# A graph layer whose row tiles move as 128 rows or as 112 and 13, with row loads and query norms in another order

### What does this kernel compute?

```python
xn = _layernorm(x)
# graph layer, twice (relu between): softmax over the edges that enter a node
h = x @ W
e = leaky_relu((h @ a_src)[src] + (h @ a_dst)[dst], 0.2)
w = exp(e - segment_max(e, dst)[dst])
out = segment_sum(h[src] * (w / segment_sum(w, dst)[dst])[:, None], dst) + b
# mixer, 12 heads of 64
qp = exp(q @ proj - max(q @ proj)); kp = exp(k @ proj - max(k @ proj))
ctx = (qp @ (kp.T @ v)) / (qp @ sum(kp) + 1e-6)
# the whole
x = x + gnn(xn) + (ctx @ Wo + bo)
top = argmax(layernorm(x) @ Wg + bg)
x = x + expert[top](layernorm(x))    # gelu(x @ W1 + b1) @ W2 + b2
```

### What does the change do?

Loads and stores of a 125-row tile become transfers of 128 rows (scratch tensors in DRAM get 128 rows a tile) or of two parts, 112 and 13 rows. The broadcast rows `row_s`, `row_1` and `row_2` go to 128 partitions. `Wo` is loaded behind the rows of key sums and of score weights. GpSimd's reload of x2, with the W2 load behind it, waits for the second `row_s`. `norm_q` of a tile comes one turn of the loop later, and its transposes stand inside the next tile's projection. The sums of the mixer's tiles 1 and 2 follow maxima 1 and 5 instead of 3 and 9, and those of 3 to 6 stand elsewhere around the first scores. In the first stage the window keys and W2's products with its attention vectors move within VectorE's order, the gathers ahead of one norm on GpSimd, and `turn_rows` ahead of the second half of V. Its core:

```diff
-        x2_d = dram("x2_d", [N, D])
-        xa_d = dram("xa_d", [N, D])
+        x2_d = dram("x2_d", [T, P, D])
+        xa_d = dram("xa_d", [T, P, D])
...
                     if t == KEYS_AT:
-                        window_keys()
                         keep_keys()
...
-                        weights_by_vectors(W2_e, arow2, vcol, 0, vc2, (0,), range(K), ald2)
+                        weights_by_vectors(W2_e, arow2, vcol, 0, vc2, (0, 1), range(K), ald2)
...
-                    if t == 2:
-                        weights_by_vectors(W2_e, arow2, vcol, 0, vc2, (1,), range(K), ald2)
+                    if t == KEYS_AT - 1:
+                        window_keys()
...
-                sp.dma_start(row_s[:R], self.es_d.to_broadcast([R, N])).then_inc(self.row_s_ld, 16)
+                sp.dma_start(row_s, self.es_d.to_broadcast([P, N])).then_inc(self.row_s_ld, 16)
...
-                    sp.dma_start(both[:, :, cols], self.cc_d[:, cols].unsqueeze(0).to_broadcast([R, 2, cols.stop - cols.start])).then_inc(loaded, 16)
+                    sp.dma_start(both[:, :, cols], self.cc_d[:, cols].unsqueeze(0).to_broadcast([P, 2, cols.stop - cols.start])).then_inc(loaded, 16)
...
                 g1.load_row_s(sp)
-                sp.dma_start(Wo_s, Wo.rearrange("(k p) n -> p k n", p=P)).then_inc(wold, 16)
                 sp.wait_ge(ks_Tc, 1)
...
+                sp.dma_start(Wo_s, Wo.rearrange("(k p) n -> p k n", p=P)).then_inc(wold, 16)
                 sp.dma_start(b1_row, b1.partition_broadcast(P)).then_inc(b1ld, 16)
+
+                def load_x(t):
+                    if t + 1 < T:
+                        sp.dma_start(xe[t % 3], x[t * R:t * R + P, :]).then_inc(x5ld[t % 3], 16)
+                    else:
+                        for lo, hi in ROWS:
+                            sp.dma_start(xe[t % 3][lo:hi], x[t * R + lo:t * R + hi, :]).then_inc(x5ld[t % 3], 16)
...
                 pool.wait_ge(g1.y_mm, 3 * B)
+                pool.wait_ge(g2.row_s_ld, 16)
                 for b in range(B):
...
-                    pool.dma_start(x_all[:R, 2 * b:2 * b + 2, :], x2_d[2 * b * R:(2 * b + 2) * R, :].rearrange("(t p) d -> p t d", p=R)).then_inc(x2_back, 16)
+                    pool.dma_start(x_all[:, 2 * b:2 * b + 2, :], x2_d[2 * b:2 * b + 2].rearrange("t p d -> p t d")).then_inc(x2_back, 16)
...
                 shift_q(0)
-                norm_q(0)
...
+                    if t > 1:
+                        norm_q(t - 1)
                     shift_q(t)
+                    if t == 1:
+                        norm_q(0)
...
-                    if t in (3, 9):
-                        add(1 + t // 9)
+                    if t in (1, 5):
+                        add(1 + t // 5)
                 g2.shift_dve(dve)
-                for t in range(3, 6):
-                    add(t)
+                add(3)
+                add(4)
                 g2.first_score_dve(dve)
-                add(6)
+                add(5)
                 g2.att_dve(dve, 0)
-                for t in range(7, T):
+                for t in range(6, T):
                     add(t)
...
                         if quarter == 3:
                             last.then_inc(q_mm, 1)
+                        if quarter % 2:
+                            transpose_q(t - 2, a, a)
...
-                    if t <= HOOKED:
-                        for a in range(2):
-                            transpose_q(t - 1, a, a)
```

More of the change, by code:

```diff
@@ L319, in _ @@
                 rstd_of(3)
-                rstd_of(4)
                 pool.wait_ge(wins, 96)
@@ L324, in _ @@
                     nc.gpsimd.indirect_dma_start(win[h][:R], None, windows, bass.IndirectOffsetOnAxis(win_i[:R, h:h + 1], 0)).then_inc(gath[h], 16)
-                for t in range(5, T):
+                for t in range(4, T):
                     rstd_of(t)
@@ L741, in _ @@
                         nc.tensor.matmul(ps[:, 7, 500:501], ones, key_n, start=True, stop=True).then_inc(u_mm1, 1)
-                    project_half(XT[t], Wv_s, 4, 1).then_inc(v_mm, 1)
                     if t >= FOLD_AT:
@@ L750, in _ @@
                         turn_rows(WqP, t - FOLD_AT, 2)
+                    project_half(XT[t], Wv_s, 4, 1).then_inc(v_mm, 1)
                     if slots[3] is not None:
@@ L852, in load_rows @@
                 sp.wait_ge(self.cc_st, 16)
-                both = mem[:R, AT_R + N:AT_R + 3 * N].rearrange("p (n d) -> p n d", n=2)
+                both = mem[:, AT_R + N:AT_R + 3 * N].rearrange("p (n d) -> p n d", n=2)
                 first = slice(0, 2 * R)
@@ L1043, in gps_layer @@
         MIXER = {(3, 0): 0, (3, 1): 1, (4, 0): 2, (4, 1): 3, (5, 0): 4, (6, 0): 5}
-        BEST_BY, TURN_AT, SCORE_AT = 4, 5, 7
+        BEST_BY, TURN_AT, SCORE_AT, ATT_AT = 4, 5, 7, 9
         HOOKED, HOOK_BANKS = T - 2, (6, 4)
@@ L1073, in _ @@
                     store_mT(t)
-                    if t == TURN_AT - 1:
+                    if t == TURN_AT - 2:
                         g1.store_columns(sp)
@@ L1082, in _ @@
                 sp.dma_start(bb_row, b2.partition_broadcast(P)).then_inc(bold, 16)
-                sp.dma_start(xe[0][:R], x[0:R, :]).then_inc(x5ld[0], 16)
+                load_x(0)
                 for g in range(3):
@@ L1089, in _ @@
                 for u in range(1, 3):
-                    sp.dma_start(xe[u][:R], x[u * R:(u + 1) * R, :]).then_inc(x5ld[u], 16)
+                    load_x(u)
                 for t in range(3, T):
@@ L1103, in _ @@
                     sp.wait_ge(m_a, t - 2)
-                    sp.dma_start(xe[u][:R], x[t * R:(t + 1) * R, :]).then_inc(x5ld[u], 16)
+                    load_x(t)
                 sp.wait_ge(m_mm, T)
@@ L1113, in rows @@
                     if t >= 2:
-                        sp.wait_ge(x1_st[u], t // 2 * 16)
+                        sp.wait_ge(x1_st[u], t // 2 * 32)
                         sp.wait_ge(xl_rd, t - 1)
-                    sp.dma_start(x6[u][:R], xa_d[t * R:(t + 1) * R, :]).then_inc(xald[u], 16)
+                    sp.dma_start(x6[u], xa_d[t]).then_inc(xald[u], 16)
                 rows(0)
@@ L1175, in _ @@
                     extra(t, 0)
-                    for piece in pieces[2:8]:
+                    if t >= 2:
+                        keep_qT(t - 2, 0, 0)
+                    for piece in pieces[2:6]:
+                        penalty_piece(*piece)
+                    if t >= 2:
+                        keep_qT(t - 2, 1, 1)
+                    for piece in pieces[6:8]:
                         penalty_piece(*piece)
@@ L1180, in _ @@
                         penalty_piece(*piece)
-                    if t <= HOOKED:
-                        for a in range(2):
-                            keep_qT(t - 1, a, a)
                     if t == TURN_AT:
@@ L1201, in relu @@
                     act.wait_ge(o_r, b * 2 + (u + 1))
-                    act.dma_start(x2_d[(2 * b + u) * R:(2 * b + u + 1) * R, :], x2s[u][:R]).then_inc(x2_st[u], 16)
+                    act.dma_start(x2_d[2 * b + u], x2s[u]).then_inc(x2_st[u], 16)
                 g1.act_all(act, relu, keep_last_qT)
@@ L1207, in store_xa @@
                     act.wait_ge(m_b, t + 1)
-                    act.dma_start(xa_d[t * R:(t + 1) * R, :], xa[t % 4][:R]).then_inc(xa_st[t % 4], 16)
+                    act.dma_start(xa_d[t], xa[t % 4]).then_inc(xa_st[t % 4], 16)
                 act.wait_ge(es2_T, 1)
@@ L1223, in store @@
                     act.wait_ge(g2.o_rd, t + 1)
-                    act.dma_start(x1_d[t * R:(t + 1) * R, :], x6[u][:R]).then_inc(x1_st[u], 16)
+                    for lo, hi in ROWS:
+                        act.dma_start(x1_d[t * R + lo:t * R + hi, :], x6[u][lo:hi]).then_inc(x1_st[u], 16)
                     act.wait_ge(xl_rd, t + 1)
-                    act.dma_start(xl_d[t * R:(t + 1) * R, :], xl[u][:R]).then_inc(xl_st[u], 16)
+                    for lo, hi in ROWS:
+                        act.dma_start(xl_d[t * R + lo:t * R + hi, :], xl[u][lo:hi]).then_inc(xl_st[u], 16)
                 g2.act_all(act, store)
                 for u in range(2):
-                    act.wait_ge(x1_st[u], 16 * B)
-                    act.wait_ge(xl_st[u], 16 * B)
+                    act.wait_ge(x1_st[u], 32 * B)
+                    act.wait_ge(xl_st[u], 32 * B)
             @block.vector
@@ L1298, in _ @@
                         find_best(p)
+                    if t == ATT_AT:
+                        dve.wait_ge(mT_st[1], 16 * MT_GROUP.count(1))
+                        g1.att_dve(dve, 0)
+                    if t > 1:
+                        norm_q(t - 1)
                     shift_q(t)
+                    if t == 1:
+                        norm_q(0)
                     for p in now[2:]:
                         find_best(p)
[L1302 to L1305, removed]
                     while now and made < T and made <= now[-1] + 4:
@@ L1313, in _ @@
                         g1.first_score_dve(dve)
+                norm_q(T - 1)
                 def finish(b, u):
```

(4 more changed lines are left out.)

### Where does the old version spend its time?

One profiled execution on the slowest core, in us unless ns is written; L12 is line 12 of the kernel. 1 busy time (PEld: TensorE's weight loads), 2 busy tenths in 40 slices (PEclk: granted clock), 3 DMA queues, 4 the chain that ended last, 5 costly groups with the idle time before them and its releaser, 6 DMA issues. The chain is left out here.

```text
span 1063.1 us, 11174 instructions
## 1 busy us (share of the span) xinstructions
PE 965.2 (91%) x4330; PEld 677.8 (64%) x4331; DVE 521.0 (49%) x822; ACT 210.6 (20%) x349; POOL 69.2 (7%) x111
## 2 busy tenths in 40 slices
PE   7998999998599999999999496999999995699995
PEld 6665667665365677787785253678787783555553
DVE  3778756633686863435313164256657525122322
ACT  4010222222252433133000002022032000113120
POOL 1100000000000000000001000000000000222321
PEclk9999999999799999999999788999999997599998
DMA  9954300003202323000006734372112012823330
GB/s 284 347 169 108 2 1 1 1 1 105 84 29 91 119 58 89 15 15 30 15 15 173 188 121 149 136 241 87 43 45 87 30 59 79 295 89 125 106 103 28
DMA packets 43095, 100.00 MB, mean 94 GB/s; under 512 B 8381, under 2 KB 19110, under 8 KB 42791
## 3 DMA queue, kind: packets, MB, share of 16 engines
q1 hardware_dynamic: 30974, 62.98, 19.7%
q0 software_dynamic: 6048, 20.79, 6.6%
q10 hardware_dynamic: 6024, 15.56, 4.3%
HBM read 76.24 MB, written 29.96 MB: 100 GB/s over the span
## 5 line engine op out<-in xcount | busy, mean ns | idle before, releaser
L144 PE MATMUL ps<-mem 128*125 128x384 f32 (+1 forms) x960 | 330.6, 498 | 31.2 <-DVE mem L1342 16.9
L144 PEld LDWEIGHTS ps<-mem 128*125 128x125 f32 x960 | 178.7, 191 | 154.7 <-issue 33.1
L956 PE MATMUL ps<-mem 125*128 125x250 f32 x1200 | 255.4, 374 | 2.7 <-DVE mem L901 1.6
L956 PEld LDWEIGHTS ps<-mem 125*128 125x128 f32 x1200 | 227.2, 189 | 31.8 <-issue 2.2
L974 PE MATMUL ps<-mem 128*125 128x384 f32 x480 | 157.3, 486 | 0.7 <-ACT mem L1155 0.7
L974 PEld LDWEIGHTS ps<-mem 128*125 128x125 f32 x480 | 88.7, 187 | 63.6 <-ACT mem L1155 1.0
L901 DVE SCALAR_TENSOR_TENSOR mem<-mem 125x2500 f32<-125x2500 f32 x10 | 27.6, 2762 | 100.4 <-PE ps L956 99.9
L881 ACT ACTIVATE mem<-mem,es 125x250 f32<-125x250 f32 x100 | 42.7, 493 | 141.8 <-DVE mem L1381 60.7
L1771 PE MATMUL ps<-mem 128*128 x156 | 53.8, 503 | 1.3 <-ACT mem L1624 0.7
L1752 PE MATMUL ps<-mem 128*128 x156 | 54.3, 505 | 0.6 <-issue 0.6
L457 DVE TENSOR_TENSOR mem<-mem 128x2560 f16<-128x2560 f16 (+1 forms) x50 | 50.9, 1078 | 0.0
(11 more groups left out here) (208 smaller groups left out, 809.1 us busy)
## 6 DMA issues: line engine op xcount, KB each, us to landing
mem<-L_ffn_W SPq DMA_DIRECT2D x8, 1152.0 KB, 12.1
x_d<-mem ACTq DMA_DIRECT2D x20, 375.0 KB
mem<-L_gnn_W SPq DMA_DIRECT2D x3, 2304.0 KB, 21.3
mT_d<-mem SPq DMA_DIRECT2D x10, 375.0 KB, 2.7
mem<-x SPq DMA_DIRECT2D x10, 375.0 KB
mem<-mT_d SPq DMA_DIRECT2D x10, 375.0 KB, 14.2
mem<-x_d POOLq DMA_DIRECT2D x5, 750.0 KB, 13.7
xa_d<-mem ACTq DMA_DIRECT2D x10, 375.0 KB
```

What stands on the lines that cost most here:

```text
L144: last = nc.tensor.matmul(ps[:R, bank + a, 0:HALF + a * more], lhs[:, k, :], w[:, k, a * HALF:(a + 1) * HALF + a * more], start=(k == 0), ...
L956: last = nc.tensor.matmul(ps[:, n, k % 2 * 2 * R:(k % 2 + 1) * 2 * R], x_all[:R, j, k * P:(k + 1) * P], att[:R, j, :], start=(j == 0), sto ...
```

### How long did it take before?

| what | value |
|---|---|
| median of 3 runs (lowest, highest) | 1067.72 us (1065.6, 1067.81) |
| the profiled execution's own time; its span | 1064.83 us; 1063.1 us |
| PE busy; DVE; ACT; POOL | 965.2 us (91%); 521.0 (49%); 210.6 (20%); 69.2 (7%) |
| 270 to 300 us: PE busy, granted clock | 22.20 of 30 us, 0.81 |
| 580 to 615 us: PE busy, granted clock | 18.15 of 35 us, 0.77 |
| 615 to 690 us: PE busy, granted clock | 64.95 of 75 us, 0.90 |
| 690 to 830 us: PE busy, granted clock | 140.00 of 140 us, 1.00 |
| DMA, whole span | 100.00 MB, mean 94 GB/s |

### Did it help?

New time over old: 0.9539, so faster.

The changed kernel takes 1017.44 us (median of 4 runs, 1015.01 to 1018.84) against 1066.66 us before in the same comparison: a ratio of 0.9539, with a 95% interval of 0.9512 to 0.9566. That is 49.2 us. The profile is that of the fastest of the four runs. Its span went from 1063.1 to 1013.3 us; TensorE's busy time from 965.2 to 953.7 us, so 11.5 us of the 49.8 are busy time and 38.3 us are idle time. The mean granted clock of TensorE went from 0.952 to 0.978.

The account below looks back on a forecast made before the run. TensorE, busy for 91% of the span, was taken to bound the kernel, so only idle time could go. Terms 28 + 9 + 2 - 1 = 38 us took 1067.7 to 1030 us, range 1018 to 1045.

Parts of the forecast that it names:

- idle time of TensorE as all that could go: Whole kernel: TensorE is busy for 91% of the span, so only its idle time can go, in four pieces.
- 28 us in the mixer stage: Mixer stage: 25 of 25.8 us of TensorE waits gained, plus 3 us for the lower granted clock behind the gap.
- 9 in the query stage: Query stage: the 11.7 us wait for the first norm shrinks to 3 to 4 us; 9 us gained with the clock.
- 2 in the first stage: First stage: the 3.3 us wait for the window keys shrinks by 2 us, since weight products fill an idle stretch.
- a late copy before the first attention product: Before the first attention product: a late copy costs 1 us back.
- the two last stages' nothing: Second graph layer and experts: the forecast's sum held no term for them.
- 25 of 25.8 us of waits: Mixer stage: TensorE's waits of 16.9 us for VectorE's sum and 8.9 us for an mT tile give 25 us.
- 3 us of clock: Mixer stage: 3 us more gained for the lower granted clock behind the gap.
- the row of scores was late because it stood behind the reloads of x2 and W2: Mixer stage: VectorE waited 23.2 us for this row behind those reloads; going first, it should land near 590 to 593.
- the danger that the prediction itself had named: Mixer stage: reloads, 6 MB after the row, delay mT or the second layer by over 38 us; about 1075 us, slower 0.03.
- The 128 partitions of the row: Mixer stage: the row of scores, 625 KB on 128 partitions, lands in about 6 us, scaled from ks_d's 3.8 us.
- 3 to 4 us of the wait for the first norm: Query stage: this much wait stays, since VectorE first does a maximum, a shift and the norm, some 8 us.

### Why the prediction missed its range

The prediction was 1030 us, 1018 to 1045; 1017.44 us lies 0.6 us below. It took idle time of TensorE as all that could go and added up 28 us in the mixer stage, 9 in the query stage and 2 in the first stage, less 1 us for a late copy before the first attention product. The traces show 30.8 us in the mixer stage, 5.4 in the query stage (the late copy's place included), 6.9 in the first stage, and 6.6 us in the two last stages, which the prediction had put at nothing.

The steps that failed are the first stage's 2 us, which measured 6.9, and the two last stages' nothing, which measured 6.6; the query stage, too high by 2.6 us, hid a part of both. That only idle time can go did not hold either: 11.5 of the 49.8 us between the two profiles are busy time, with the mean granted clock up from 0.952 to 0.978. Two of the four runs, 1018.17 and 1018.84 us, lie inside the range, and the clock in the experts' stage alone is worth some 4 us between kernels (below), so the side on which the median fell is partly luck. In the mixer stage the size was right, but the cause was only half named.

**The main cause of the measured outcome** is the shape of the transfers. With the shapes alone changed, and no order, the kernel took 1031.85 us against 1066.02, 34.2 of the 49.2 us; with the orders alone it took 1057.11 us, 8.9 us. The rest, 6.1 us, is what each does only with the other. In the stretch from the second layer's scores to its first product, shapes alone brought 102.43 to 79.27 us, orders alone to 108.11, both to 71.62. With only the row tiles (x, x2, xa and the second layer's results) back at 125 rows the stretch was 101.11 us: the row tiles are the larger part, the broadcast rows (83.42 us with them alone back) the smaller.

What 125-row moves cost is above all what stands behind them. In the kernel before that was the row of scores: its small store (4.9 KB) let its load go 5.6 us later, and the row was used 19.3 us after its issue; with the shapes alone changed, 5.5 and 7.3 us. With every order changed and only the row tiles at 125 rows it was the next small store: 9.8 KB issued at 600.24 us, while the reload that now starts later and the W2 load behind it were under way, let the loads that wait for it go 28.5 us later, against 3.8 us with 128-row tiles, and mT's loads stood behind those in the same queue. In the kernel before, whose reload was over by then, that store took 6.3 us.

How little of the DMA engines such moves use shows in the kernel before between 656 and 672 us, when the reload and W2 had landed and SyncE's loads and ScalarE's stores, mostly of 125 rows, were all that moved. The last two numbers are the mean busy share of the sixteen DMA engines and GB/s:

```profile
656.00:672.00 16.00, 15.28 (x42) 8.80 (x43) 3.86 (x3) 0.00 (x0) 0.00 (x0) 0.86 0.33 129
```

In the mixer stage after, from 568 to 600 us, they are 0.86 and 335 GB/s. At a full share both come to the same, 391 and 390 GB/s, so with 125 rows a smaller share of the engines was at work here, at the same rate. With the row tiles alone back at 125 rows and the reload beside them, from 568 to 600 us, they are 0.78 and 193.

The Trainium skill, page "DMA: Bandwidth & Descriptors", section "Why a DMA increments its semaphore by 16 and not by 1", says that a transfer is spread over the largest number of engines, up to 16, that divides the slowest dimension of both sides, and that transfers through the hardware queues use the lowest-numbered of them; it notes an exception for some copies that GpSimd issues. By that rule, as an estimate, 128 rows go to 16 engines and 125 rows to 5. The share of 0.33 agrees, since five of sixteen engines are 0.31; the trace does not tell which engines they were.

**Mixer stage, 28 us predicted, 30.8 measured.** The prediction took 25 of 25.8 us of waits and 3 us of clock; the waits for the sum and for mT went from 25.8 to 0.2 us, and the granted clock between 580 and 615 us, which was 0.77 before, was 1.00 between 570 and 605 after. It held that the row of scores was late because it stood behind the reloads of x2 and W2. The row did gain from going first (10.2 us from issue to use with the orders alone, 19.3 before), but the step from there to the stage's time failed: with the orders alone the stage took 5.7 us longer, because TensorE then waited 28.5 us for mT. That is the danger that the prediction itself had named, reloads that start after the row and delay mT, and the new shapes took it away. With the shapes changed, taking out the wait that holds the reloads back gave 1021.38 us and a stretch of 73.72 us, so the hold is worth 2.1 us. The 128 partitions of the row were in the prediction; that the row tiles themselves were the larger cause was not.

**Query stage, 9 us less 1 us predicted, 5.4 measured.** The prediction left 3 to 4 us of the wait for the first norm, and that step was right: TensorE waited 4.0 us for the first norm (11.7 before), and the norm no longer waited for the row of key sums but for VectorE's own maximum and shift. What was too high is the clock that it added, and the later waits were missing. After the 4.0 us wait six matmuls still took 4.15 us where 2.15 is usual, at a granted clock of 0.52 from 267 to 272 us; after the 11.7 us wait they had taken 4.05 us, so the shorter wait gave no clock back. Two later waits for VectorE added 1.0 us (shortly before the first attention product) and 0.7 us, and two for ScalarE's copies grew from 0.5 to 1.8 us in all. The timeline of the kernel after shows the chain:

```profile
258.40 1.46 DVE L859 CUSTOM_DVE_ANT_0 mem<-mem 125x1250 f32<-125x1250 bf16 x1 [3.28 <-ACT mem L1156]
...
262.64 0.95 DVE L1287 TENSOR_TENSOR mem<-mem 125x768 f32<-125x768 f32 x1
...
266.09 0.89 PE L1430 MATMUL ps<-ident,mem 125*128 125x125 f32 x3 [4.01 <-DVE mem L1295]
...
267.42 4.15 PE L144 MATMUL ps<-mem 128*125 128x384 f32 x6
```

and that of the kernel before the same two steps:

```profile
276.38 1.49 PE L1416 MATMUL ps<-ident,mem 125*128 125x125 f32 x6 [11.72 <-DVE mem L1284]
...
277.65 4.05 PE L144 MATMUL ps<-mem 128*125 128x384 f32 x6
```

The move of the norm and of Wo was not even needed for this gain: with shapes alone, Wo still ahead and the norm in its old place, the same stretch took 317.31 us against 318.01. There the row of key sums came sooner, the wait was 6.8 us, and the six matmuls behind it took 2.82 us.

**First stage, 2 us predicted, 6.9 measured.** The prediction let the 3.3 us wait for the window keys shrink by 2 us; it went to nothing, and the granted clock from 90 to 100 us from 0.83 to 1.00. What the prediction left out is `turn_rows` ahead of the second half of V: the copy of its transposes then runs beside that product, where TensorE had waited 0.5 us for it in five tiles. The first half of K in two successive tiles of the kernel after:

```profile
146.93 4.11 PE L144 MATMUL ps<-mem 128*125 128x384 f32 x12
...
168.71 4.12 PE L144 MATMUL ps<-mem 128*125 128x384 f32 x12
```

and in the kernel before:

```profile
152.12 4.11 PE L144 MATMUL ps<-mem 128*125 128x384 f32 x12 [0.49 <-ACT mem L347]
...
174.55 4.11 PE L144 MATMUL ps<-mem 128*125 128x384 f32 x12 [0.49 <-ACT mem L347]
```

The two are 21.78 us apart after and 22.43 us before, where each waited 0.49 us for that copy. The 0.65 us in each of five tiles is 3.3 us. That part was read from the traces, not run by itself; with every order as changed the first stretch is as short when all shapes or the row tiles' go back (249.26 and 250.43 us, against 250.35 after and 257.27 before), and with the shapes alone changed it is not (257.68), so it is the orders'.

**The second layer's end and the experts, nothing predicted, 6.6 us measured.** 1.6 us go with the last stores as 112 and 13 rows: the second layer's stretch was 217.05 to 217.06 us in every kernel that had them so and 218.65 to 218.89 in those that had not. The other 5.0 us are largely the granted clock and not the change. The first 24 products of the experts took 8.00 us in the kernel after:

```profile
883.23 8.00 PE L1765 MATMUL ps<-mem 128*128 x24 [0.58 <-issue]
```

and 10.24 us in the kernel that differs from it only in the broadcast rows' shape:

```profile
895.12 10.24 PE L1765 MATMUL ps<-mem 128*128 x24 [0.61 <-issue]
```

Before they took 10.74 us, and in no other kernel under 9.98. The granted clock was 1.00 from 883 to 891 us in the first of these, 0.79 from 895 to 906 us in the second, and 0.75 from 928 to 939 us in the kernel before. The last 12 products took 4.13 us after and 5.83 before, so the two places make 4.4 of the 5.0 us. The experts' instructions are the same in every kernel here; in the five with 128-row tiles their stretch went from 156.27 us (the kernel after) to 160.39, so some 4 us come and go without a change that bears on them. The rest is about what seven waits for ScalarE differ by, 4.3 us in all in each kernel with 128-row tiles and 5.0 in each with 125; no run shows why.

### What carries over to other kernels?

Moves of 125 rows cost little while nothing that TensorE needs stands behind them: with the earlier sums, a row of scores that came 3.7 us later cost TensorE no wait. They cost much when small stores, and loads that wait for them, share their way: here 34 of 49 us came from moving 128 rows, or 112 and 13, in place of 125. Look in the timeline for the time from a small store to the load that waits for it (1.2 to 3.8 us here when the way is free, 28.5 when not) before putting a late row down to its place in a queue. Give transfers a good shape before changing their order: in the mixer stage the orders that take 7.65 us off with good shapes added 5.7 us without them.

### What did the runs show of the hardware that was not expected?

The load behind a store of 9.8 KB, issued with the reload of x2 or the W2 load under way, could go only 28.5 us later where all row tiles moved as 125 rows, 10.7 us where only x2 did, and 3.8 us where none did. And after a wait of 4.0 us on TensorE the granted clock was 0.52 of full speed from 267 to 272 us, close to the lower of its two levels (1.2 of 2.4 GHz), and six matmuls took 4.15 us where 2.15 is usual. They had taken 4.05 us behind the wait of 11.7 us in the kernel before, so the shorter wait did not give the clock back; behind one of 6.8 us, with the shapes alone changed, they took 2.82 us. The Trainium skill, page "TensorE: Matmul & The Clock Gate", section "What's actually happening", describes two levels of the clock, 1.2 and 2.4 GHz, of which the lower is the default; the 0.52 agrees.
